# Scans from PSUM, identities on VectorE, and a reordered end of the prologue in a two-layer FFN and mixture kernel

### Which function is being tuned?

```python
# layer 0
scores = einsum('bsa,a->bs', tanh(x @ W1 + b1), v)
masked = where(mask, scores[:, None, :], -1e30)        # mask by type: l<=j, l>=j, l!=j
pooled = einsum('bjl,bld->bjd', softmax(masked), x) / cnt
h = bitlinear(layernorm(pooled), w1, b1)
x = x + bitlinear(layernorm(gelu(h)), w2, b2)
# layer 1
expert = einsum('bsf,efd->ebsd', silu(x @ Wg[e]) * (x @ Wu[e]), Wd[e])
mix = (1 - sg) * sum_e(fside[e] * expert[e]) + sg * shared
x = x + (silu(mix @ w_gate.T) * (mix @ w_up.T)) @ w_down.T
```

### Which lines change?

VectorE no longer copies the score row from PSUM to SBUF; both running maxima read PSUM, with a constant row of -1e30 as the second operand. The products of slot 7 wait for the scans instead of the copy. For tile 0, VectorE scales the six identities right after it has the kinds, and GpSimd does so only for later tiles. ScalarE takes low halves 10 and 11 (expert 3) both after slot 34, does one silu on a single column before the last slot, and some of TensorE's idle products move.

```diff
-LOW_TAKE = {7: (0,), 9: (1, 2, 3, 4), 21: (5, 6), 23: (7, 8), 29: (9,), 31: (10,), 33: (11,)}
+LOW_TAKE = {7: (0,), 9: (1, 2, 3, 4), 21: (5, 6), 23: (7, 8), 29: (9,), 34: (10, 11)}
-IDLE_IN_BANK_OF = {20: (14, 6), 28: (4, 8), 30: (1, 8), 34: (1, 10), 36: (2, 10), 38: (4, 10)}
+IDLE_IN_BANK_OF = {20: (14, 6), 28: (4, 8), 30: (1, 8), 35: (1, 9), 36: (2, 9), 38: (4, 9)}
...
+        neg_row = sb("neg_row", [NB, S])
-        srow = hid[0:NB, 0, 0:S]
-        mrow = srow
+        mrow = hid[0:NB, 0, 0:S]
...
             pool.memset(mask[:, :, :, :], 0.0).then_inc(const_ok, 1)
+            pool.memset(neg_row[:, :], NEG)
...
-                    at_least(pool, scal_ok, 6)
                     at_least(pool, diff_ok, NB * t)
-                if slot in (2, 3, 4):
+                if slot in (2, 3, 4) and t > 0:
...
+                if slot == END:
+                    act.activation(warm[:, :], half[:, 0:1], ACT.Silu)
                 layer0(slot, 0)
...
+            def first_kind_id():
+
+                dve.wait_ge(const_ok, 9)
+                dve.wait_ge(scal_ok, 6)
+                for b in range(NB):
+                    for k in range(3):
+                        ins = dve.tensor_scalar(kind_id[:, b, k, :], ident_bf[:, :], kind_all[:, k, b:b + 1], None,
+                                                ALU.mult)
+                ins.then_inc(kind_ok, 3)
...
                 if slot == 4:
                     dve.wait_ge(srow_ps, t + 1)
-                    dve.tensor_copy(srow, bank_b[0:NB, 0:S]).then_inc(srow_ok, 1)
-                    dve.wait_ge(srow_ok, t + 1)
-                    dve.tensor_tensor_scan(pmax[:, 1:S + 1], srow, srow, NEG, ALU.max, ALU.max)
-                    dve.tensor_tensor_scan(smax[:, 1:S + 1][:, ::-1], srow[:, ::-1], srow[:, ::-1], NEG,
+                    srow = bank_b[0:NB, 0:S]
+                    dve.tensor_tensor_scan(pmax[:, 1:S + 1], srow, neg_row[:, :], NEG, ALU.max, ALU.max)
+                    dve.tensor_tensor_scan(smax[:, 1:S + 1][:, ::-1], srow[:, ::-1], neg_row[:, :], NEG,
                                            ALU.max, ALU.max).then_inc(scan_ok, 1)
...
                 if slot == 0:
                     kinds()
+                    first_kind_id()
                     sum_weights()
...
                     pe.wait_ge(scol_ok, t + 1)
-                    pe.wait_ge(srow_ok, t + 1)
+                    pe.wait_ge(scan_ok, t + 1)
                     pe.wait_ge(kind_ok, 3 * t + 3)
```

More of the change, by code:

```diff
@@ L295, in build @@
         scol_ok = sem("scol_ok")
-        srow_ok = sem("srow_ok")
         scan_ok = sem("scan_ok")
```

### Where does the old version spend its time?

How to read it: one execution, slowest core, us unless ns; L and a number is a source line. 1 busy time by engine, 2 the same in 40 slices (tenths; PEclk the granted TensorE clock), 3 DMA queues, 4 the chain that set the end, 5 groups by cost and what they waited for, 6 DMA issues and landing times.

```text
span 440.9 us, 6160 instructions
## 1 busy us (share of the span) xinstructions
PE 415.8 (94%) x1945; PEld 313.4 (71%) x1949; DVE 295.2 (67%) x621; ACT 286.9 (65%) x497; POOL 199.6 (45%) x211
## 2 busy tenths in 40 slices
PE   7888899989899999999999999999999999999995
PEld 5656567867567667767677777777677888888873
DVE  4789467689796565857985564857985654545543
ACT  6388765777778447487696546577696555555553
POOL 8311162526455463543546552643556245355431
PEclk9999989999999999999999989999999999999998
DMA  8441301021000000000000000000000000000001
GB/s 246 141 144 48 97 25 49 25 64 56 1 0 1 26 0 0 2 0 1 25 0 2 24 1 0 1 1 1 25 1 0 1 0 2 0 1 0 1 1 49
DMA packets 14769, 11.73 MB, mean 27 GB/s; under 512 B 1424, under 2 KB 11920, under 8 KB 14736
## 3 DMA queue, kind: packets, MB, share of 16 engines
q1 hardware_dynamic: 14496, 11.32, 8.4%
q10 hardware_dynamic: 240, 0.02, 0.0%
HBM read 10.28 MB, written 1.05 MB: 26 GB/s over the span
## 4 chain that ended last, share of the span: by engine, by line
PE 52%; DVE 17%; ACT 15%; issue 11%; POOL 4%; another core or an unknown queue 0%; ACTq 0%; DVEq 0%; POOLq 0%
DVE silu L964 7%; PE gate_ps L1173 5%; PE up_ps L1173 5%; PE up_ps L1175 5%; PE up_ps L1174 5%; PE down_ps L1173 5%; PE down_ps L1175 5%; PE gate_ps L1175 5%; PE down_ps L1174 5%; PE gate_ps L1174 5%; ACT silu L645 5%; ACT h_hi L639 2%; DVE lnx L875 1%; ACT L645 1%; ACT hid L616 1%
## 5 line engine op out<-in xcount | busy, mean ns | idle before, releaser
L546 POOL TENSOR_TENSOR h_lo<-silu,h_hi 128x512 fp32r<-128x512 f32 x115 | 153.6, 1336 | 168.7 <-ACT h_hi L639 168.5
L964 DVE TENSOR_TENSOR silu<-silu,up_ps 128x512 f32<-128x512 f32 x156 | 106.8, 685 | 103.2 <-ACT silu L645 51.8
L639 ACT ACTIVATE h_hi<-silu 128x512 fp32r<-128x512 f32 x156 | 98.4, 631 | 111.0 <-DVE silu L964 111.0
L645 ACT ACTIVATE silu<-gate_ps 128x512 f32<-128x512 f32 x156 | 91.5, 586 | 12.5 <-PE gate_ps L1175 7.3
L1173 PE MATMUL gate_ps<-xT_hi,wx_hi 128*128 128x512 f32 x140 | 61.5, 439 | 2.7 <-ACT silu L645 2.4
L1173 PE MATMUL up_ps<-xT_hi,wx_hi 128*128 128x512 f32 x144 | 59.1, 411 | 1.9 <-DVE silu L964 1.9
L1175 PE MATMUL up_ps<-xT_hi,wx_lo 128*128 128x512 f32 x144 | 57.5, 399 | 0.0
L1174 PE MATMUL up_ps<-xT_lo,wx_hi 128*128 128x512 f32 x144 | 57.3, 398 | 0.0
L1173 PE MATMUL down_ps<-h_hi,wx_hi 128*128 128x512 f32 x144 | 57.2, 397 | 0.0
L1174 PE MATMUL down_ps<-h_lo,wx_hi 128*128 128x512 f32 x144 | 56.9, 395 | 0.0
L1175 PE MATMUL down_ps<-h_hi,wx_lo 128*128 128x512 f32 x144 | 56.9, 395 | 0.0
(11 more groups left out here) (211 smaller groups left out, 601.4 us busy)
## 6 DMA issues: line engine op xcount, KB each, us to landing
stage<-in_L_cond_Wg SPq DMA_DIRECT2D x8, 256.0 KB, 2.9
stage<-in_L_cond_Wu SPq DMA_DIRECT2D x8, 256.0 KB, 2.6
stage<-in_L_cond_Wd SPq DMA_DIRECT2D x8, 256.0 KB, 3.1
xin<-in_x SPq DMA_DIRECT2D x4, 256.0 KB, 2.6
out<-x_all SPq DMA_DIRECT2D x4, 256.0 KB, 2.2
x_all<-in_L_ffn_w SPq DMA_DIRECT2D x2, 256.0 KB, 3.6
b_bc<-in_L_ffn_b SPq DMA_DIRECT2D x1, 256.0 KB, 4.6
g_bc<-in_L_ffn_ln_g SPq DMA_DIRECT2D x1, 256.0 KB, 4.7
```

The costliest lines, as they stand in the source:

```text
L546: pool.tensor_tensor(h_lo[:, g % RING, :], prod[:, g % 3, :], h_hi[:, g % RING, :].bitcast(F32), ALU.subtract).then_inc(lo_pool_ok, 1)
L639: act.activation(h_hi[:, g % RING, :], prod[:, g % 3, :], ACT.Copy).then_inc(hi_ok, 1)
L645: act.activation(silu[:, g % 3, :], gate_ps[:, g % 2, :], ACT.Silu).then_inc(silu_ok, 1)
L964: dve.tensor_tensor(prod[:, g % 3, :], silu[:, g % 3, :], up_ps[:, g % 2, :], ALU.mult)\
```

### What were the times without the change?

| | |
|---|---|
| time, median of 3 | 443.88 us (442.42 to 445.69) |
| profiled execution | 442.69 us, span 440.9 us |
| mean granted TensorE clock | 0.989 |
| busy TensorE / VectorE / ScalarE / GpSimd | 94% / 67% / 65% / 45% of the span |
| granted clock between 60 and 70 us | 0.83 |
| first product of layer 1 | at 51.6 us |

### Faster or slower?

Slower: a run takes 0.57% more time than it did.

The changed kernel takes 445.79 us (445.17 to 447.64) against 443.82 us before: ratio 1.0057, 95% interval 1.0038 to 1.0077, so some 2 us slower, where about 1 us of gain was forecast. Run once more on another occasion it took 445.32 us against 443.26, ratio 1.0052 (1.0025 to 1.0078).

A forecast was written before the change was run, and what follows sets the result against it. TensorE bounds the run, but the change acts in the prologue's chain over all engines. Gains of 0.5 + 0.15 + 0.4, about 1.0 us off 443.9, gave 442.8 us, range 440.3 to 445.2.

The forecast's parts named there:

- the size of the identities: Prologue, VectorE: a 128x128 identity about 0.2 us, six 1.1 us, pushing the weight sums from 7.69 to about 8.6 us.
- no term for the clock: Whole run: stretches of lowered TensorE clock may move the time a microsecond or two either way; not in the sum.
- the loop's 0.4 us: Tiles 1 to 3: VectorE loses the copy and the scan may shorten; TensorE's waits there total 0.4 us, counted as gain.
- its way to the slower side: Tile 0: VectorE's identities collide with GpSimd's masks, 0.5 us each, six 3 us, time 445.2; slower by over 1%: 0.08.
- The removed wait: Prologue, tile 0: TensorE's mask products waited 1.34 us for GpSimd's identities; about 0.5 us is left as gain.
- a gain of 0.15 us: Prologue's end: a 0.48 us low half leaves the chain, but ScalarE is free only about 0.15 us earlier.
- This term: Prologue's end: two low halves and silu's 1.28 us table load run ahead of the first tile's high half on ScalarE.
- The backward scan: Tiles 1 to 3, VectorE: 1.70 us in the median, may get shorter with one operand in PSUM.
- the rest of the change: Parts other than the identities: 0.15 us at the prologue's end and 0.4 us in tiles 1 to 3.

### Why was the prediction wrong?

**The main cause.** Forecast were 442.8 us (440.3 to 445.2); measured were 445.79 us, against 443.82 before. The six scaled identities stand on VectorE ahead of the two sums of the weights, and TensorE, which works in order, takes the product of these sums before the scores. In the profiled execution the identities took 2.18 us, the sums ended at 9.35 instead of 7.69 us, and the scores began at 9.71 instead of 8.06 us. Two runs show that this is what costs the time. With the identities moved behind the sums, and nothing else altered, the kernel took 441.81 us, 4.0 us less than the changed kernel and 2.0 less than the kernel before (443.78 us on that occasion). With TensorE taking the scores ahead of the product of the sums, and the identities left where they were, it took 442.20 us, against 443.26 before and 445.32 for the changed kernel on the same occasion. Each alone turns the loss into a gain. With the identities back on GpSimd and all else changed, the time was 443.12 us, so the other parts do not carry the loss.

**The failed steps: the size of the identities, and no term for the clock.** The prediction gave six identities 1.1 us, so that TensorE would slip 0.9 us against a wait of 1.34 us that falls away, and 0.5 us would be left. They took 2.18 us and TensorE slipped 1.65 us, more than the wait: a loss of 0.3 us in place of the gain, so 0.8 us of the 3.0 us by which the forecast missed. This size alone would have left the forecast at 443.6 us, inside its range; with the loop's 0.4 us, which did not come either, at 444.0. Of the 1.8 us that remain, 0.9 go with a lower mean clock, told below, which the sum held at nothing; the rest is not settled by any run. The 1.1 us is right for identities that run alone: behind the sums they took 1.05 us, 242 ns each. Ahead of the sums they ran beside GpSimd's three mask selects of 0.62 us, and took 242 to 656 ns each. The prediction named this collision as its way to the slower side, from one 128x8 subtraction of 0.53 us beside the selects, and priced it at 3 us for all six. That is above the 2.18 us measured, and by the prediction's own sum it gives some 444.7 us, not the 445.2 stated; but the direction and the mechanism were those.

The Trainium skill, "SBUF — State Buffer", section "Who interferes with whom", says that VectorE's `tensor_scalar` can run in a mode that takes the port pair which it shares with GpSimd, and that whichever comes first holds the pair for its whole instruction while the other is blocked. The trace agrees: the first three identities ended at 6.53, 7.10 and 7.67 us, each some 0.05 us behind a select (6.48, 7.05 and 7.62 us), and the next three took 242 ns each.

**What was left out of the sum: the clock.** The prediction allowed a microsecond or two for it either way, and tied it to nothing that the change does. In the profiled execution TensorE idled 1.80 us ahead of the product of the sums and then ran at 0.53 of its clock from 12 to 15.5 us, where it had run at 1.00 before. This added 1.43 us between the scores and the mask products, 1.05 of them in ten idle products that TensorE runs just ahead of the mask products (2.33 us instead of 1.28); a wait had followed these before and hidden them. With the identities behind the sums the clock was 1.00 there and the same stretch took 4.24 us instead of 5.83. With the 1.65 us of slip and the 1.34 us of wait that fell away, it gives the 1.74 us (1.65 - 1.34 + 1.43) by which the mask products were late. In a second profiled execution of the changed kernel the scores began at 9.71 us again, the clock was 0.66 from 10 to 20 us, and the mask products began at 17.16 us, 3.36 us later than before.

Over many executions the mean clock was 0.9858 with the change, 0.9888 before, and 0.9923 and 0.9922 in the two variants that cured the loss. At 315 us per unit, fitted over 120 executions of six kernels, the change lost 0.9 us to the clock and 0.9 us at the same clock. The timeline accounts for 0.3 us of the latter; that a fall in the prologue, where the chain runs through TensorE, costs more than the mean slope says is argued and not shown. Why the mean clock is lower is open. When TensorE's wait was filled with idle products the mean clock rose to 0.9900 and the time fell to 443.86 us, but in that kernel's profiled execution the clock fell in the same place, with a wait of only 0.58 us before it, and the first product of layer 1 began at 53.19 us, no earlier than in the changed kernel (53.20).

**The removed wait was real.** That taking the identities from GpSimd is worth something was right: of the 1.34 us of waiting that they caused, some 1 us comes back once they hold up nothing else. At the same clock the kernel with the identities behind the sums is 1.1 us faster than before, and the one with the scores first 0.9 us. The same change with the identities on GpSimd is level with before (0.0 us), so this gain goes with the identities.

**The end of the prologue.** ScalarE takes two low halves later and loads silu's table earlier; the forecast was a gain of 0.15 us, since the table load would hold up ScalarE. VectorE's last reciprocal of a row block's maximum was 1.79 us late and the tile's high half 1.66 us, so 0.13 us were regained between them. ScalarE finished the table load at 52.29 us, after the transposes were done at 52.01 us. This term held, but it hides a cost: the high half, which had followed the transposes by 0.04 us, now followed by 0.40 us, and the early table load gave nothing in return, as silu began 1.11 us behind the first product of layer 1 and had begun 1.10 us behind it before.

**The main loop.** The backward scan was forecast to get shorter with one operand in PSUM, and it did, from 1.70 to 0.65 us. Whether the operand did it is not shown: with the copy gone, the scan also began some 0.2 us ahead of a subtraction on GpSimd, where it had begun some 0.2 us behind it. The 0.4 us that the prediction credited to the loop do not show: what TensorE waits for VectorE's products there went from 1.9 to 1.7 us, and with the identities on GpSimd the rest of the change, forecast at 0.55 us, is worth 0.0 +- 0.4 us at the same clock. So VectorE had slack there, and the shorter scan only made more of it.

The Trainium skill, "SBUF — State Buffer", section "Who interferes with whom", also says that a VectorE instruction with two SBUF inputs contends with GpSimd's reads. The loop of the kernel before agrees: a backward scan that began at 65.39 us, behind a GpSimd subtraction that ran from 65.17 to 66.62, ended at 67.16 us and so took 1.77 us. Its prologue does not show it: there the two scans, each with both inputs in SBUF, ran beside GpSimd's identities and took 0.68 and 0.78 us.

### What carries over to other kernels?

Before work is put ahead of something on an idle-looking engine, look who waits for that something: a small reduction that nobody needs soon can stand at the head of another engine's in-order queue. Put the moved work behind what others wait for (here 441.81 against 445.79 us for the same instructions), or reorder the queue that would wait (442.20 us). Price a VectorE operation by what GpSimd does at that moment, not by its duration elsewhere.

### What did the hardware show unexpectedly?

- The kernel before, unaltered, took 441.70 to 447.90 us in one set of 29 executions, and the mean granted clock, 0.981 to 0.995, went along with it. One profile is thus weak evidence on the clock: it fell between 10 and 20 us in both profiled executions of the changed kernel (0.83 and 0.66) and in those of three variants (0.83 each: wait filled, identities on GpSimd, scores first), of which the last two were faster than before.
- Filling TensorE's wait with idle products did not keep the clock up in that stretch (0.83 from 10 to 20 us with the wait down to 0.58 us), while a wait of 1.39 us, in the run with the identities behind the sums, was followed by a clock of 1.00, and one of 1.40 us, in the second profiled execution of the changed kernel, by 0.66.
- Most of VectorE's scalings and subtractions that began during one of GpSimd's mask selects ended just behind it, whatever they had to do: the identities of the changed kernel (656 ns at most, 242 ns alone) 0.05 us behind, and, with the identities behind the sums, two operations on the kinds (0.54 and 0.53 us, 128x8) at 7.01 and 7.58 us, 0.02 us behind selects that ended at 6.99 and 7.56. The sums of the weights were not held: the two took 1.28 us beside the selects in the kernel before, and 1.27 us in the changed kernel, where the selects were over.
